# A fused selective-scan and ternary feed-forward layer on eight cores: in-projection ahead of the small products, diagonal convolution taps, moved sums and tanh

## The chip, the cores and the metric

The kernel runs on the 8 NeuronCores of one Trainium2 chip. All cores run the same program on their own part of the data, without talking to each other. The time is device microseconds of the slowest core.

## The reference

```python
x = x + _L0_xattn_ref(ctx_1024, _layernorm(x), ...)   # selective scan, gated by silu(z)
x = x + _L0_ffn_ref(_layernorm(x), w1, g1, w2, g2, w3, g3)

def _ssm_forward(hidden_states, z, ...):               # hidden_states: ctx, [4, 256, 128]
    x = einsum('ed,bld->bel', in_proj_w, hidden_states)             # 256 channels e
    xc = causal depthwise convolution of x with 4 taps per channel
    u = silu(xc + conv_b)
    x_dbl = einsum('ke,bel->bkl', x_proj_w, u)                      # dt (8), B (16), C (16)
    delta = softplus(einsum('er,brl->bel', dt_proj_w, dt_lo) + dt_proj_b)
    # per channel and state n: state = state * exp(delta * A) + delta * u * B;  y = sum_n state * C
    return (y + D * u) * silu(z)

def _linear_bit(x, w, g):
    xq = act_quant(g * x * rsqrt(mean(x * x) + 1e-8))  # round to 127 levels of the row's maximum
    wq = round(tanh(w / (mean(|w|) + 1e-8))) * arctanh(mean(|w|))   # three values
    return einsum('bsd,od->bso', xq, wq)
# ffn: h = silu(_linear_bit(x, w1, g1)) * _linear_bit(x, w2, g2);  out = _linear_bit(h, w3, g3)
```

x is [4, 256, 256], the hidden width of the feed-forward part is 1024.

## The kernel before

Each core makes 128 output rows: half of one sequence. It computes the scan over a window of 256 steps (the other half-window is zero for the first half of a sequence), with the 256 channels as two halves e = 0, 1 of 128 partitions. Everything is written by hand for the five engines, with semaphores; each engine works through its own list in order.

**Start.** SP issues the loads: `hd` (head: parameters, window of ctx and in-projection weights), `xpw`, `xr` (rows of x for silu(z)), then w1 in two chunks, w2 in two, the first chunk of w3 (L233 to L247). `sm`, 8 rows with the factors of dt, comes by ScalarE's queue (L424). TensorE first runs 6 warm-up matmuls of 512 bf16 columns on a zero tile (`keep_warm`, L269). Then L278 spreads the taps of the second channel half over the partitions (a product of 8 rows of ones with `sm`), L282 is the in-projection of half 0, L285 multiplies the low-rank factors of dt into full weights `wdt` (8 rows, both halves), and L290 is in-projection and convolution of half 1 in one: four products with weights already multiplied by a tap (`w4`, made by DVE at L689), on shifted windows. Half 0 gets its taps on DVE (L698) from PSUM, after ScalarE's L436. ScalarE copies `wdt` (L439) and makes `u` for both halves (L441, L443). L299 is delta before softplus: for each output half o, a sum over both halves of u. DVE's relu (L713), fold (L718) and the softplus steps follow.

**Scan.** For 8 pairs of states and 2 channel halves, 16 units: ScalarE makes the decays (L467, two per unit), GpSimd spreads B over diagonals (`bdiag`, L571), TensorE multiplies (`times_b`, L342), DVE scans (L751), GpSimd multiplies by C (`hc`, L606; C comes back as `crow` by way of DRAM, L250 to L254), TensorE adds up (L353). The scan into a state buffer waits until the product of three pairs before is made. In between ScalarE takes five sums of |w| (L430), DVE the sixth (L786, ahead of the first scan).

**Feed-forward.** ScalarE takes tanh of the three weights (`w_tanh`, L498: w1 in two halves, w2, w3), then turns the quantised transposes into bf16 (`xq`, L527, L530), the silus (L535), the squares (L539). DVE gates, normalises and quantises (L799 to L824), rounds the weights (`w_round`, L771: 1024 columns each), makes the hidden products (L834) and half of `hg` (L843; GpSimd the other half, L656), the maximum (L848), `hq` (L858). ScalarE rounds the second half of w3 in two passes (L521, L523) and a quarter of hq (L546). TensorE transposes (L412), ScalarE copies three of the quarters `hqt` and DVE one (L549, L863), L418 is the last product, L868 the output. Warm-up matmuls fill TensorE's two waits (14 and 16).

## Time and profile before

| | |
|---|---|
| time, median of 3 | 60.19 us (59.74 to 60.47) |
| the profiled execution | 59.97 us |
| its span, slowest core | 57.4 us (54.0 to 57.4 over the cores) |
| busy: TensorE, DVE, ScalarE, GpSimd | 83%, 70%, 72%, 47% of the span |
| bytes moved by DMA | 5.90 MB, 36.5% of 16 engines' span |

The span is from the first to the last instruction of one core; what lies between it and the time (2.6 us here) is start and end outside the program. Rows are of core 6, the slowest, where nothing else is said.

### The profile page before, as it was taken

The numbers are of one execution on the slowest core, as the hardware profiler recorded it, in microseconds if no ns is written. First come the engines' busy times: TensorE is split into PE (matmuls) and PEld (weight loads), VectorE is DVE, ScalarE is ACT, GpSimd is POOL, SyncE is SP. The second block draws the span as 40 slices with busy tenths as digits, with TensorE's granted clock in tenths as the row PEclk, the third lists the DMA queues.
The fourth block names the chain that finished last, engine by engine and source line by source line (L and its number), as shares of the span: only waits on it lengthen the run. The fifth ranks groups of instructions, "written<-read, shape, count | busy, mean of one in ns | idle before, by whom it ended". The sixth has DMA issues, their size and how long they took to land.

```text
span 57.4 us, 792 instructions; the slowest of 8 cores (54.0 to 57.4 us)
## 1 busy us (share of the span) xinstructions
PE 47.4 (83%) x218; PEld 31.5 (55%) x218; DVE 40.4 (70%) x79; ACT 41.3 (72%) x85; POOL 26.9 (47%) x57
## 2 busy tenths in 40 slices
PE   3999999999983899997999993998994095998900
PEld 1330557777951588874888881894422073445500
DVE  1000469000899999999999999997998927989430
ACT  0800126029497779999999999998999988799600
POOL 5004000000004488649999958498287606883000
PEclk9999999999999999999999999999999999999999
DMA  0694898996000089999970000000000000000002
GB/s 0 142 287 139 215 351 248 304 303 243 21 0 6 0 46 214 266 359 225 323 303 17 6 0 0 0 0 0 0 0 0 0 0 0 6 0 0 0 0 91
DMA packets 3108, 5.90 MB, mean 103 GB/s; under 512 B 392, under 2 KB 1944, under 8 KB 3104
## 3 DMA queue, kind: packets, MB, share of 16 engines
q1 hardware_dynamic: 3088, 5.83, 36.5%
q10 hardware_dynamic: 16, 0.03, 0.4%
q8 instruction: 1, 0.02, 0.1%
q14 instruction: 3, 0.02, 0.1%
HBM read 5.72 MB, written 0.14 MB: 102 GB/s over the span
## 4 chain that ended last, share of the span: by engine, by line
PE 44%; DMA 14%; ACT 13%; DVE 13%; issue 7%; POOL 4%; DVEq 0%; POOLq 0%; ACTq 0%
PE ps L342 13%; DMA crow<-c_rows 11%; ACT wraw L498 9%; PE ps L290 6%; PE ps L269 5%; PE ps L285 3%; PE ps L278 3%; PE ps L299 3%; DVE state L751 3%; DMA c_rows<-cr 2%; PE ps L353 2%; POOL hc L606 2%; DVE amax L848 2%; PE ps L282 2%; PE ps L412 2%
## 5 line engine op out<-in xcount | busy, mean ns | idle before, releaser
L751 DVE TENSOR_TENSOR_SCAN state<-decay,ps 128x512 f32<-128x512 f32 x16 | 17.9, 1195 | 0.0
L342 PE MATMUL ps<-bdiag,dut 128*128 128x256 f32 x64 | 15.5, 385 | 0.9 <-POOL bdiag L571 0.9
L467 ACT ACTIVATE decay<-ndelta,aexp 128x255 f32<-128x255 f32 x32 | 13.6, 503 | 0.0
L342 PEld LDWEIGHTS ps<-bdiag,dut 128*128 128x128 f32 x64 | 11.3, 190 | 3.1 <-POOL bdiag L571 1.5
L571 POOL TENSOR_SCALAR_AFFINE_SELECT bdiag<-bt 128x512 f32<-128x512 f32 x8 | 5.1, 642 | 13.8 <-DVE bt L777 13.1
L606 POOL TENSOR_TENSOR hc<-state,crow 128x512 f32<-128x512 f32 (+1 forms) x8 | 9.6, 1210 | 3.0 <-DVE state L751 1.7
L269 PE MATMUL ps<-warm 128*128 128x512 bf16 x36 | 9.6, 422 | 1.0 <-DVE warm L681 1.0
L269 PEld LDWEIGHTS ps<-warm 128*128 128x128 bf16 x36 | 3.7, 106 | 5.2 <-issue 1.1
L498 ACT ACTIVATE wraw<-wraw,w_inv 128x1024 f32<-128x1024 f32 (+1 forms) x4 | 6.0, 1566 | 0.2 <-DVE w_inv L765 0.2
L430 ACT ACTIVATE wq<-wraw 128x1024 bf16<-128x1024 f32 x5 | 5.3, 1054 | 0.0
L353 PE MATMUL ps<-ident,hc 128*128 128x128 f32 x32 | 4.4, 274 | 0.3 <-DVE hc L759 0.3
L353 PEld LDWEIGHTS ps<-ident,hc 128*128 128x128 f32 x32 | 3.7, 141 | 0.9 <-DVE hc L759 0.5
L689 DVE TENSOR_TENSOR w<-hd,ps 128x512 f32<-128x512 f32 x1 | 0.7, 690 | 4.7 <-PE ps L278 4.7
L713 DVE TENSOR_SCALAR relu<-ps,hd 128x256 f32<-128x256 f32 x2 | 1.0, 484 | 4.2 <-PE ps L299 4.2
L399 PE MATMUL ps<-wq,xq 128*128 128x256 bf16 x16 | 2.1, 272 | 2.1 <-ACT xq L527 1.4
L290 PE MATMUL ps<-hd,w 128*128 128x256 f32 (+3 forms) x8 | 3.8, 652 | 0.0
L436 ACT ACTIVATE xc<-ps,hd 128x256 f32<-128x256 f32 x1 | 0.6, 565 | 4.3 <-PE ps L282 4.3
L771 DVE TENSOR_SCALAR wq<-wraw 128x1024 bf16<-128x1024 f32 x5 | 3.3, 683 | 0.0
L290 PEld LDWEIGHTS ps<-hd,w 128*128 128x128 f32 x8 | 2.5, 330 | 1.2 <-issue 0.7
L399 PEld LDWEIGHTS ps<-wq,xq 128*128 128x128 bf16 x16 | 1.4, 97 | 2.7 <-issue 2.5
L299 PE MATMUL ps<-u,wdt 128*128 128x256 f32 x8 | 2.7, 493 | 0.0
L656 POOL TENSOR_TENSOR hg<-hb,g3b 128x256 f32<-128x256 f32 x2 | 1.4, 728 | 2.5 <-DVE hb L834 2.5
(131 smaller groups left out, 72.4 us busy)
## 6 DMA issues: line engine op xcount, KB each, us to landing
wraw<-w SPq DMA_DIRECT2D x6, 512.0 KB, 8.9
crow<-c_rows SPq DMA_DIRECT2D x2, 512.0 KB, 7.0
g3b<-g SPq DMA_DIRECT2D x1, 512.0 KB, 9.0
hd<-head SPq DMA_DIRECT2D x1, 277.5 KB, 3.2
xr<-x_rows SPq DMA_DIRECT2D x1, 256.0 KB, 4.8
g12b<-g SPq DMA_DIRECT2D x1, 256.0 KB, 8.6
xo<-x_own SPq DMA_DIRECT2D x1, 128.0 KB, 9.2
out<-ob SPq DMA_DIRECT2D x1, 128.0 KB, 1.9
```

Of the source, the lines that this page charges most:

```text
L269: pe.matmul(ps[:, bank, :], warm[:].broadcast_to([P, P]), warm[:].broadcast_to([P, 512]), start=True, stop=True)
L290: last = pe.matmul(ps[:, BANK_IN[1], back:WIN], w4[:, DC - 1 - back, :], ctx[:, 0:WIN - back], start=back == 0, stop=back == DC - 1)
L299: last = pe.matmul(ps[:, BANK_Y[o], 0:WIN], wdt[:, i, o * P:(o + 1) * P], u[:, i, :], start=i == 0, stop=i == NE - 1)
L342: last = pe.matmul(to[:, :, h * P:(h + 1) * P], dut[:, h, e * P:(e + 1) * P], bdiag[:, g, 2 * h:2 * h + 2, :], start=True, stop=True)
L353: last = pe.matmul(ps[:, BANK_Y[e], 0:P], hc[:, g % HBUFS, e, n, :], ident[:], start=False, stop=g == PAIRS - 1 and n == 1, is_transpose=True)
L399: last = pe.matmul(ps[:, (BANK_GATE, BANK_UP)[w][qd], 0:QH], xq[:, 2 * w + kt, :], wq[:, w, at:at + QH], start=kt == 0, stop=kt == 1)
L430: act.activation(wq[:, n, c * WC:(c + 1) * WC], wraw[:, n, c * WC:(c + 1) * WC], ACT.Abs, accum_out=wsum[:, c, n:n + 1]).then_inc(s["wabs_ ...
L467: last = act.activation(decay[:, g % ABUFS, e, n, 1:WIN], ndelta[:, e, 1:WIN], ACT.Exp, scale=aexp[:, a:a + 1])
L498: act.activation(part, part, ACT.Tanh, scale=w_inv[:, n:n + 1]).then_inc(s["wtanh_done"], 1)
L571: pool.affine_select(out=bdiag[:, g], in_=columns.unsqueeze(2).broadcast_to([P, HALVES * 2, P]), compare_op=ALU.is_equal, fill=0.0, base=0 ...
L606: pool.tensor_tensor(hc[:, g % HBUFS, 0:tiles], state[:, g % SBUFS, 0:tiles, :, own], crow[:, 2 * g:2 * g + 2].unsqueeze(1).broadcast_to([ ...
L751: dve.tensor_tensor_scan(state[:, g % SBUFS, e].rearrange("p n l -> p (n l)"), decay[:, g % ABUFS, e].rearrange("p n l -> p (n l)"), ps[:, ...
```

## The change

1. **Start.** The loads are reordered: the first chunk of w1 directly behind the head, then `xpw`, `xr` and the rest. The 8-row tap product and `w4` are gone. TensorE: 8 warm-up matmuls, in-projection of half 1, of half 0, dt weights of half 0 (8 rows), convolution of half 1 with four diagonal matrices `tdiag` as weights on the copied in-projection `xin1`, then dt weights of half 1. DVE makes the four diagonals from the identity; ScalarE copies `xin1` ahead of half 0, and `wdt` in two parts, the second behind u of half 1. The second half of the products of L299 waits for that part.
2. **Sum.** DVE's sum of |w| comes ahead of its statistics of `xr`; the two aggregations go from there to where the sum was.
3. **Feed-forward.** tanh of the third weight goes behind the squares on ScalarE. The rounding of the second half of w3 goes from ScalarE's two passes to one on DVE, the rounding of w2's second half ahead of the first hidden product, and all four `hqt` copies to ScalarE. A rounding of w1 waits only for its own half of the tanh.

```diff
-        WARM_START, WARM_FFN, WARM_DOWN = 6, 14, 16
-        HQT_ACT, HQT_DVE = (0, 1, 3), (2,)
+        WARM_START, WARM_FFN, WARM_DOWN = 8, 14, 16
...
             sp.dma_start(hd[:], head).then_inc(s["ld_head"], 16)
-            sp.dma_start(xpw[:], xproj_w).then_inc(s["ld_proj"], 16)
...
+            load_weights(0, 0)
+            sp.dma_start(xpw[:], xproj_w).then_inc(s["ld_proj"], 16)
             sp.dma_start(xr[:], x_rows.rearrange("(e p) d -> p e d", p=P)).then_inc(s["ld_rows"], 16)
-            load_weights(0, 0)
             load_weights(0, 1)
...
+            pe.wait_ge(s["ld_head"], 16)
+            pe.matmul(ps[:, BANK_IN[1], 0:WIN], hd[:, C_INW + P:C_END], ctx, start=True, stop=True
+                      ).then_inc(s["in1_done"], 1)
+            pe.matmul(ps[:, BANK_IN[0], 0:WIN], hd[:, C_INW:C_INW + P], ctx, start=True, stop=True
+                      ).then_inc(s["in0_done"], 1)
...
+                pe.matmul(ps[:, BANK_T, e * DI:(e + 1) * DI], sm[:, R_XDT + e * P:R_XDT + (e + 1) * P],
+                          sm[:, R_DTW:R_END], start=True, stop=True).then_inc(s["wdt_ps"], 1)
...
+            dt_weights(0)
+            pe.wait_ge(s["xin1_done"], 1)
             for back in range(DC):
-                last = pe.matmul(ps[:, BANK_IN[1], back:WIN], w4[:, DC - 1 - back, :], ctx[:, 0:WIN - back],
+                pe.wait_ge(s["tdiag_done"], back + 1)
+                last = pe.matmul(ps[:, BANK_CONV, back:WIN], tdiag[:, DC - 1 - back, :], xin1[:, 0:WIN - back],
                                  start=back == 0, stop=back == DC - 1)
             last.then_inc(s["conv1_done"], 1)
-
             pe.wait_ge(s["wdt_done"], 1)
+            dt_weights(1)
...
                     if o == 0:
+                        pe.wait_ge(s["wdt_done"], i + 1)
...
-            act.wait_ge(s["in_done"], 1)
+            act.wait_ge(s["in1_done"], 1)
+            act.activation(xin1[:], ps[:, BANK_IN[1], 0:WIN], ACT.Copy).then_inc(s["xin1_done"], 1)
+            act.wait_ge(s["in0_done"], 1)
...
+            copy_wdt(0)
             act.wait_ge(s["conv_tap"], DC - 1)
             act.activation(u[:, 0, :], xc[:], ACT.Silu).then_inc(s["u0_done"], 1)
             act.wait_ge(s["conv1_done"], 1)
...
+            copy_wdt(1)
...
-            for n in (1, 2):
-                w_tanh(n)
...
+            w_tanh(1)
...
-            w_round(2, 1, 1)
+            w_tanh(2)
...
-            for qd in HQT_ACT:
+            for qd in range(4):
...
-            dve.tensor_tensor(w4[:], hd[:, C_INW + P:C_END].unsqueeze(1).broadcast_to([P, DC, P]),
-                              ps[:, BANK_TAPS, :].rearrange("p (k o) -> p k o", k=DC), ALU.mult
-                              ).then_inc(s["w4_done"], 1)
+            dve.wait_ge(s["ident_ready"], 2)
+            for back in range(DC):
+                w = C_CONVW + 2 * DC - 1 - back
+                dve.tensor_scalar(tdiag[:, DC - 1 - back, :], ident[:], hd[:, w:w + 1], None, ALU.mult
+                                  ).then_inc(s["tdiag_done"], 1)
...
+            sum_abs(*DVE_SUM)
             dve.wait_ge(s["ld_rows"], 16)
             for e in range(NE):
                 dve.bn_stats(zst[:, e, :], xr[:, e, :]).then_inc(s["zst_done"], 1)
-            for e in range(NE):
-                dve.wait_ge(s["zst_done"], e + 1)
-                dve.bn_aggr(zmv[:, e, :], zst[:, e, :]).then_inc(s["zmv_done"], 1)
...
-            n, c = DVE_SUM
-            dve.wait_ge(ld_w[n][c], 16)
-            dve.tensor_reduce(wsum[:, c, n:n + 1], wraw[:, n, c * WC:(c + 1) * WC], AX, ALU.add,
-                              apply_absolute_value=True).then_inc(s["wabs_dve"], 1)
+            for e in range(NE):
+                dve.wait_ge(s["zst_done"], e + 1)
+                dve.bn_aggr(zmv[:, e, :], zst[:, e, :]).then_inc(s["zmv_done"], 1)
...
-            hidden(0)
             w_round(1, 1)
-            for qd in range(1, 4):
+            for qd in range(4):
                 hidden(qd)
...
             w_round(2, 0)
-            for qd in HQT_DVE:
...
+            w_round(2, 1)
```

## Rows read from the trace of the kernel before

**Rows 1.** Spans and mean granted TensorE clock, two of the eight cores.

```profile
core 0: 54.0 us, clock 0.968
...
core 6: 57.4 us, clock 1.000
```

**Rows 2.** Timeline, TensorE: start us, us from first start to last end, what, count.

```profile
0.98 2.74 PE L269 MATMUL ps<-warm 128*128 128x512 bf16 x6 [0.98 <-DVE warm L681]
3.68 2.07 PE L278 MATMUL ps<-sm,ones 8*128 8x512 f32 x2
5.68 1.22 PE L282 MATMUL ps<-hd 128*128 128x256 f32 x2
6.83 2.07 PE L285 MATMUL ps<-sm 8*128 8x256 f32 x4
8.83 3.76 PE L290 MATMUL ps<-hd,w 128*128 128x256 f32 x8
12.39 2.57 PE L299 MATMUL ps<-u,wdt 128*128 128x256 f32 x8
```

**Rows 3.** Two lines' instructions, durations ns min/median/max; L269 within the first 5 us.

```profile
L269 PE MATMUL ps<-warm x6: 610/634/634, 1.0 to 3.1; 128*128 128x512 bf16 x6
...
L299 PE MATMUL ps<-u,wdt x8: 379/380/641, 12.4 to 14.6; 128*128 128x256 f32 x8
```

**Rows 4.** Core 0, windows: us, busy PE, PEld, DVE, ACT, POOL, granted clock, DMA.

```profile
3.70:7.10 3.40, 3.40 (x12) 1.86 (x12) 1.64 (x3) 1.16 (x2) 0.73 (x2) 1.00 0.79 120
7.10:10.50 3.40, 3.40 (x9) 2.48 (x9) 1.36 (x6) 1.37 (x3) 0.00 (x0) 0.50 1.06 325
```

**Rows 5.** Timeline of DVE over the start.

```profile
7.60 1.51 DVE L698 SCALAR_TENSOR_TENSOR xc<-ps,hd,xc 128x255 f32<-128x255 f32 x3 [1.05 <-ACT xc L436]
9.04 0.74 DVE L705 BATCH_NORM_STATS2 zst<-xr 128x6 f32<-128x256 f32 x2
14.14 0.48 DVE L713 TENSOR_SCALAR relu<-ps,hd 128x256 f32<-128x256 f32 x1 [4.14 <-PE ps L299]
```

**Rows 6.** Timelines of DVE, ScalarE and GpSimd over the scans.

```profile
19.73 1.21 DVE L786 TENSOR_REDUCE wsum<-wraw 128x1 f32<-128x1024 f32 x1
20.86 17.88 DVE L751 TENSOR_TENSOR_SCAN state<-decay,ps 128x512 f32<-128x512 f32 x16
...
35.39 1.69 ACT L467 ACTIVATE decay<-ndelta,aexp 128x255 f32<-128x255 f32 x4
...
25.81 1.27 POOL L606 TENSOR_TENSOR hc<-state,crow 128x512 f32<-128x512 f32 x1 [2.07 <-DMA crow<-c_rows]
```

**Rows 7.** Timeline of GpSimd: the first work that waits for the head.

```profile
4.51 0.72 POOL L565 TENSOR_SCALAR ddiag<-ident,hd 128x128 f32<-128x128 f32 x2 [2.97 <-DMA hd<-head]
```

**Rows 8.** Timelines of ScalarE, DVE and GpSimd over the feed-forward part.

```profile
40.50 4.92 ACT L498 ACTIVATE wraw<-wraw,w_inv 128x1024 f32<-128x1024 f32 x3
43.79 1.88 DVE L771 TENSOR_SCALAR wq<-wraw 128x1024 bf16<-128x1024 f32 x3
45.33 0.45 ACT L527 ACTIVATE xq<-ps,negm 128x256 bf16<-128x256 f32 x1
...
47.77 1.41 POOL L656 TENSOR_TENSOR hg<-hb,g3b 128x256 f32<-128x256 f32 x2 [2.66 <-DVE hb L834]
48.52 0.75 DVE L834 TENSOR_TENSOR hb<-sg,ps 128x256 f32<-128x256 f32 x2 [0.30 <-PE ps L399]
49.29 0.71 POOL L661 TENSOR_SCALAR ms<-ssq,ccsq 128x1 f32<-128x1 f32 x1
49.98 1.22 DVE L848 TENSOR_REDUCE amax<-hg 128x1 f32<-128x1024 f32 x1
50.21 0.34 POOL L664 TENSOR_SCALAR ms<-ssq,ccsq,ms 128x1 f32<-128x1 f32 x1 [0.22 <-ACT hsq L539]
52.77 1.20 ACT L549 ACTIVATE hqt<-ps,negm 128x256 bf16<-128x256 f32 x3
```

**Rows 9.** The page's DMA issues: count, KB each, median us from issue to landing.

```profile
wraw<-w SPq DMA_DIRECT2D x6, 512.0 KB, 8.9
```

More of the change, by code:

```diff
@@ L40 @@
 C_CONVW = C_D + NE
-C_CONVB = C_CONVW + DC
+C_CONVB = C_CONVW + NE * DC
 C_DTB = C_CONVB + NE
@@ L49 @@
 R_DTW = R_XDT + DI
-R_TAPS = R_DTW + DI
-R_END = R_TAPS + DC * P
+R_END = R_DTW + DI
 BANK_IN = (0, 1)
 BANK_T = 2
-BANK_TAPS = 7
+BANK_CONV = 7
 BANK_Y = (3, 4)
@@ L108, in build @@
         ddiag = sb("ddiag", [P, NE, P])
-        w4 = sb("w4", [P, DC, P])
+        tdiag = sb("tdiag", [P, DC, P])
+        xin1 = sb("xin1", [P, WIN])
         wdt = sb("wdt", [P, NE, DI])
@@ L203, in build @@
         hg_pool hg_dve ssq_done ms_done r3_done rr3_done amax3_done am3_done rcp3_done f3max_done f3_done
-        so_done w_lifted hq_done hq_act o_done out_done""".split()
+        so_done hq_done hq_act o_done out_done""".split()
         s = {n: sem(n) for n in names}
@@ L273, in _, with dt_weights @@
             keep_warm(BANK_S, WARM_START)
-            pe.wait_ge(s["ld_small"], 16)
-            pe.wait_ge(s["ones_ready"], 1)
-            pe.matmul(ps[:, BANK_TAPS, :], ones[:], sm[:, R_TAPS:R_END], start=True, stop=True
-                      ).then_inc(s["taps_ps"], 1)
-            pe.wait_ge(s["ld_head"], 16)
-            pe.matmul(ps[:, BANK_IN[0], 0:WIN], hd[:, C_INW:C_INW + P], ctx, start=True, stop=True
-                      ).then_inc(s["in_done"], 1)
-            for e in range(NE):
-                last = pe.matmul(ps[:, BANK_T, e * DI:(e + 1) * DI], sm[:, R_XDT + e * P:R_XDT + (e + 1) * P],
-                                 sm[:, R_DTW:R_TAPS], start=True, stop=True)
-            last.then_inc(s["wdt_ps"], 1)
-            pe.wait_ge(s["w4_done"], 1)
+            pe.wait_ge(s["ld_head"], 16)
[3 more added lines that the diff above has]
+                      ).then_inc(s["in0_done"], 1)
+            def dt_weights(e):
+                pe.matmul(ps[:, BANK_T, e * DI:(e + 1) * DI], sm[:, R_XDT + e * P:R_XDT + (e + 1) * P],
+                          sm[:, R_DTW:R_END], start=True, stop=True).then_inc(s["wdt_ps"], 1)
+            pe.wait_ge(s["ld_small"], 16)
+            dt_weights(0)
+            pe.wait_ge(s["xin1_done"], 1)
             for back in range(DC):
-                last = pe.matmul(ps[:, BANK_IN[1], back:WIN], w4[:, DC - 1 - back, :], ctx[:, 0:WIN - back],
+                pe.wait_ge(s["tdiag_done"], back + 1)
+                last = pe.matmul(ps[:, BANK_CONV, back:WIN], tdiag[:, DC - 1 - back, :], xin1[:, 0:WIN - back],
                                  start=back == 0, stop=back == DC - 1)
@@ L700, in _, with sum_abs @@
                                          op1=ALU.add).then_inc(s["conv_tap"], 1)
+            def sum_abs(n, c):
+                dve.wait_ge(ld_w[n][c], 16)
+                dve.tensor_reduce(wsum[:, c, n:n + 1], wraw[:, n, c * WC:(c + 1) * WC], AX, ALU.add,
+                                  apply_absolute_value=True).then_inc(s["wabs_dve"], 1)
+            sum_abs(*DVE_SUM)
             dve.wait_ge(s["ld_rows"], 16)
@@ L705, in _ @@
                 dve.bn_stats(zst[:, e, :], xr[:, e, :]).then_inc(s["zst_done"], 1)
-            for e in range(NE):
-                dve.wait_ge(s["zst_done"], e + 1)
-                dve.bn_aggr(zmv[:, e, :], zst[:, e, :]).then_inc(s["zmv_done"], 1)
             def relu_of(e):
@@ L767, in w_round @@
             def w_round(n, part):
-                dve.wait_ge(s["wtanh_done"], n + 2)
+                dve.wait_ge(s["wtanh_done"], part + 1 if n == 0 else n + 2)
                 src, dst = to_round(n, part)
@@ L860, in _ @@
             w_round(2, 0)
-            for qd in HQT_DVE:
-                dve.wait_ge(hqt_ps[qd], 1)
-                dve.tensor_scalar(hqt[:, 2 * qd:2 * qd + 2, :].rearrange("p c t -> p (c t)"), ps[:, BANK_HQ[qd], 0:QH], MAGIC,
-                                  None, ALU.subtract).then_inc(hqt_done[qd], 1)
+            w_round(2, 1)
             dve.wait_ge(s["o_done"], 1)
@@ L884 @@
     xw, conv_w = np.asarray(L0_xattn_x_proj_w), np.asarray(L0_xattn_conv_w)
-    params = np.concatenate([tiles(L0_xattn_A_log), tiles(L0_xattn_D), conv_w[:P],
+    params = np.concatenate([tiles(L0_xattn_A_log), tiles(L0_xattn_D), tiles(conv_w),
                              tiles(L0_xattn_conv_b), tiles(L0_xattn_dt_proj_b)], axis=1)
     in_w = np.asarray(L0_xattn_in_proj_w).T
-    taps = np.zeros((DR, DC * P), np.float32)
-    taps[0] = conv_w[P:].T.reshape(-1)
     shared = {
-        "small": np.concatenate([xw[:DR], np.asarray(L0_xattn_dt_proj_w).T, taps], axis=1),
+        "small": np.concatenate([xw[:DR], np.asarray(L0_xattn_dt_proj_w).T], axis=1),
         "xproj_w": tiles(xw[DR:].T).reshape(P, NE, -1),
```

21 lines of the change are left out of this document (6 added, 15 removed).

## The prediction

> **What bounds the kernel now.** I read the cores first: eight cores run the same program, but their spans differ by up to 3.4 us, and the time goes by the slowest [rows 1]. Next comes TensorE's timeline on the slowest core, number 6, with the durations of its instructions. The column of the granted clock is to be read with care there: it says 1.00 for all of core 6, but a 512-column warm-up matmul takes 0.634 us at the start, and the matmuls of L299 go from 0.641 to 0.379 us within one group [rows 2, 3]. The first is the 1.2 GHz level, the second the 2.4 GHz level. So core 6 works at half clock until about 13.7 us. On core 0 the column shows the levels: full from 3.7 us, half from 7.1 to 10.5, full from then on [rows 4]. The start of core 0 is thus 3 us shorter, and so is its span: nearly the whole difference between the cores is clock in the first 14 us.
>
> What did TensorE do meanwhile? From 3.68 to 8.8 us it ran matmuls of 8 rows (L278, L285) with only the pair of L282 on all 128 rows between them; then eight of L290, 128 rows each, and the clock rose at the end of these [rows 2]. In between DVE waited for the clocked-down chain: its first relu starts at 14.14 us [rows 5].
>
> From that relu on everything is tied: relu to first scan 6.72 us, of which the last 1.13 is the sum of |w| at 19.73; then 16 scans without a gap, (17.88 - 1.19) / 15 = 1.11 us apart, to 38.74 [rows 5, 6]. But ScalarE is hardly behind: the four decays of the last two units start at 35.39, 0.40 apart, so the pair for scan 14 is complete at 35.39 + 0.40 + 0.49 = 36.28, and scan 14 starts at 20.86 + 14 x 1.11 = 36.43. ScalarE's slack is 0.15 us [rows 6]. In the last part ScalarE is the bound: xq (L527) waits for the end of the third weight's tanh at 45.42, while DVE, done with tq, rounds weights from 43.79 on [rows 8].
>
> **The change, step by step (slowest core, TensorE late to rise).** Start: 8 warm matmuls instead of 6 at 0.427 us (2.74 us is five steps and one duration of 0.63) end the issue at 0.98 + 8 x 0.427 = 4.40 us. The head is there at about 4.45 (the ddiag products, which wait for it, start at 4.51 [rows 7]). In-projection 1 and 0 are each two 128-row instructions: 1.15 us for the first (5.68 to 6.83 [rows 2]), 0.85 for the second, so their issue ends at 6.45 and in0 is complete at about 6.6. One dt_weights is two 8-row instructions, 0.85 at half clock; TensorE is free at about 7.25. The copy xin1 is done by then: one ScalarE pass over 256 columns, 0.45 us as L527, from 5.7 [rows 8]. The four diagonal products, at most 0.36 us each (a 128x128 product on GpSimd took 0.72 / 2 [rows 7]), end by 6.0. They are hidden behind the in-projections; without that cover they would cost 0.3.
>
> Then the clock. By 6.6 us TensorE has done 128-row matmuls for 5.6 us with one small gap. Before, core 0 rose after 2.7 us of them at the start; core 6 had 4.9 us of them from 8.83 before it rose [rows 2, 4]. I take it as risen when the convolution starts at 7.25. Its eight instructions at 2.4 GHz are 0.216 apart (half of 0.427): complete at 7.25 + 0.32 + 6 x 0.216 + 0.38 = 9.25, against 8.83 + 3.76 = 12.6 before [rows 2, 3]. Behind it, a new link: dt_weights(1) follows the convolution and copy_wdt(1) follows u1 on ScalarE. Completion of dt_weights(1) at 9.7, copy to 10.1, second dt pair at 10.15, relu at 10.15 + 0.75 = 10.9. The copy on the path costs 0.2 to 0.4 us, which is in this. Relu moves from 14.14 to 10.9: **gain 3.25 us** (3.0 with a head that lands 0.5 us later, 3.5 with an early rise).
>
> DVE must be free at 10.9. The first tap began 0.7 us after the in-projection was complete (7.60 against 5.68 + 1.22 [rows 2, 5]), so now at 7.3; the three end at 8.8, the moved sum takes 1.13 to 9.9, bn_stats 0.67 to 10.5. It is free with 0.4 us to spare, if the first chunk of w1 has landed by 8.7 and the rows by 9.8. SP now issues that chunk second, directly behind the head, ahead of xpw and xr. Relu, fold and turn_b queue behind the sum on DVE, so a late chunk delays all of them.
>
> Scans: taking the sum out and putting two bn_aggr (0.3 us) in lets the first scan start 0.8 us earlier relative to relu. ScalarE's decays do not move with it, so only its slack of 0.15 remains: **gain 0.1 us**, the rest appears as gaps before the late scans. What the shift also tightens is hc L606: it waited 2.07 us for crow [rows 6]. Store and loads of crow move with relu, but the store now falls among the weight loads. I count 0.1 us loss, between 0 and 0.7. The two terms together are nothing.
>
> Last part, on the old time scale: the tanh passes of weights 0 and 1 end at 43.43, so xq follows the transposes at 44.13 instead of 45.33. DVE's four roundings are 0.60 apart from 43.79 (1.88 for three); the fourth comes in front of hidden(0), which so starts at 46.19, and the four hidden products 0.34 apart. The fourth starts at 47.2 instead of 48.86, the two hg end at about 48.3, amax starts at 48.3 instead of 49.98: 1.6 us. The silus and up-products stay just ahead of them. The squares end at 48.4, tanh of the third weight runs 48.35 to 50.3 (L498 is 1.9 us each), under amax and the small steps; third-weight roundings on DVE come at 51.0, so its slack is 0.7 us. Given back: hqt has all four passes on ScalarE, 0.37 apart, where DVE took one: 0.3 us. So 1.3 us at most [rows 8].
>
> The small GpSimd step ms on one column took 0.71 us beside DVE's two hg, where its successor took 0.34: they hinder each other. Now GpSimd's second hg (0.73 us each) overlaps DVE's hg. If these run one after the other, amax starts 0.55 later and the gain is 0.8. I take **1.15 us**. The Trainium skill, "SBUF — State Buffer", section "Who interferes with whom", says that a DVE instruction with two SBUF inputs and a GpSimd instruction that reads SBUF exclude each other for the whole instruction. By that the last part would gain the 0.8, and the time would be 56.1; without any such hindrance it would be 55.6.
>
> Sum, against the profiled execution: 57.4 - 3.25 - 0 - 1.15 = 53.0 us of span. Around the span lie 59.97 - 57.4 = 2.6 us, unchanged: 55.6. The median of before is 0.2 above its profiled execution, so **55.8 us**. Its own range is 54.9 to 56.6: gain at start 3.0 to 3.5, crow 0 to 0.7, last part 0.8 to 1.3.
>
> **The rivals.**
> The clock rises too late on one of the eight cores (chance 0.15). For: before, the rise came at another moment on each kind of core, core 0 even fell back at 7.1 us after a stretch with 8-row work, and the new order keeps one 8-row pair and a gap at the head. Against: far more 128-row work ahead. Price: eight convolution instructions at 0.427 instead of 0.216, 1.7 us, less what overlaps: 57.4 us. That is also the case in which the reordering does not do what it says.
> DVE waits for the weights (0.10). A weight chunk took 8.9 us from issue to landing [rows 9]; from 1.25 that is 10.1, sum to 11.2, bn_stats to 11.9, relu 1.0 us late: 56.8. Against: that median is of chunks with others ahead of them.
> crow is late (0.08): the wait of 2.07 us grows by more than what the early first scan leaves over, 0.5 to 1 us: 56.6.
> Slower than before (0.03): TensorE's clock falls during the scans, since the early rise shifts everything. Core 0 did fall once, while it had work [rows 4]. A unit's four matmuls of L342 then take 1.71 instead of 0.86 us, 0.6 more than a scan; with 7 such units the gain of 4.4 is gone, with 10 the kernel is slower by over 2%, with all 16 the time is 65 us. Against: no core fell after its last rise.
> The likeliest case has 0.62, a rest of 0.02 is open.
>
> **How the numbers follow.** The range 54.8 to 57.5 takes in the first case and nearly all of the next three; about 0.15 lies outside. A measurement of this kernel can tell some 2% from no change, 1.2 us: faster means under 59.0. All cases but the last are there; for combinations of two I leave 0.05 within 2%. Faster 0.92, same 0.05, slower 0.03.
>
> **What would show it.** In the profile of after: L299-like durations of 0.38 us from the convolution on, on every core, and spans within 1 us of each other; the convolution complete at 9.3 and relu at 10.9; no wait of DVE for wraw; gaps before scans 14 and 15; xq right behind the transposes; amax 1.1 to 1.6 us nearer to the end of tq. I am wrong if one core still shows 0.63 us in the convolution, if the sum of |w| starts after 9 us, or if amax waits for GpSimd.

## The result, and the profile after

The median is 56.45 us (55.58 to 57.53 in four runs), against 60.13 us of the kernel before (59.74 to 60.47): ratio 0.928, 95% interval 0.917 to 0.940, faster. Forecast were 55.8 us, range 54.8 to 57.5. The profiled execution took 55.58 us. Here and below a median is of all executions, while a ratio leaves out slow ones (four cores behind the other four at a lower granted clock, or over 1.5% above the fastest); e4 and e8 had only such executions and so have no ratio.

Cores of the kernel after: spans, and mean granted TensorE clock.

```profile
core 0: 52.3 us, clock 0.994
...
core 2: 53.9 us, clock 0.968
...
core 5: 53.3 us, clock 1.000
```

Against [rows 1] the spread between the cores has shrunk from 3.4 to 1.6 us. The slowest is core 2, and its granted clock shows a dip (cores 6 and 7, 52.8 and 52.7 us, show one too, of which more at the end). TensorE's timeline on it answers to [rows 2]:

```profile
0.98 3.60 PE L267 MATMUL ps<-warm 128*128 128x512 bf16 x8 [0.98 <-DVE warm L681]
4.37 0.77 PE L275 MATMUL ps<-hd 128*128 128x256 f32 x2
4.97 0.59 PE L277 MATMUL ps<-hd 128*128 128x256 f32 x2
5.50 0.69 PE L282 MATMUL ps<-sm 8*128 8x256 f32 x2
6.12 1.99 PE L290 MATMUL ps<-xin,tdiag 128*128 128x256 f32 x8
...
8.66 2.11 PE L301 MATMUL ps<-u,wdt 128*128 128x256 f32 x8
```

The eight convolution products take 1.99 us where they took 3.76: the 2.4 GHz level is there from the in-projection on. On all eight cores the rise came between 3.9 and 6.6 us. The first relu starts at 9.94 us here. DVE's timeline on core 5, whose relu is the latest of the eight (10.82), answers to [rows 5]:

```profile
6.92 1.52 DVE L698 SCALAR_TENSOR_TENSOR xc<-ps,hd,xc 128x255 f32<-128x255 f32 x3 [1.82 <-ACT xc L440]
8.35 1.21 DVE L706 TENSOR_REDUCE wsum<-wraw 128x1 f32<-128x1024 f32 x1
...
10.82 0.48 DVE L717 TENSOR_SCALAR relu<-ps,hd 128x256 f32<-128x256 f32 x1 [0.60 <-PE ps L301]
```

The sum of |w| follows the taps with no wait for the weights and ends well before relu. Now the scans of core 2, from the timelines of DVE, GpSimd, TensorE and ScalarE, answering to [rows 6]. Scans and pairs are counted from 0, as in the prediction; "x5" is scans 1 to 5.

```profile
15.70 1.20 DVE L755 TENSOR_TENSOR_SCAN state<-decay,ps 128x512 f32<-128x512 f32 x1
17.09 5.67 DVE L755 TENSOR_TENSOR_SCAN state<-decay,ps 128x512 f32<-128x512 f32 x5 [0.19 <-PE ps L344]
23.78 3.44 DVE L755 TENSOR_TENSOR_SCAN state<-decay,ps 128x512 f32<-128x512 f32 x3 [1.02 <-POOL hc L606]
28.18 8.05 DVE L755 TENSOR_TENSOR_SCAN state<-decay,ps 128x512 f32<-128x512 f32 x7 [0.95 <-ACT decay L477]
...
22.39 1.26 POOL L606 TENSOR_TENSOR hc<-state,crow 128x512 f32<-128x512 f32 x1 [2.83 <-DMA crow<-c_rows]
...
24.29 1.23 PE L344 MATMUL ps<-bdiag,dut 128*128 128x256 f32 x4 [1.91 <-POOL bdiag L571]
...
26.17 3.96 PE L344 MATMUL ps<-bdiag,dut 128*128 128x256 f32 x12
...
25.92 1.69 ACT L477 ACTIVATE decay<-ndelta,aexp 128x255 f32<-128x255 f32 x4
```

Two gaps stand there that before did not have. The first (1.02 us, ahead of scan 6) is the wait for crow: `hc` of pair 0 starts at 22.39 us, and scan 6 needs its buffer. The second (0.95 us, ahead of scan 9) needs another view. Its windows on core 2 (us, then busy time of PE, PEld (TensorE's weight loads), DVE, ACT, POOL, granted clock, DMA):

```profile
21.70:25.20 3.50, 1.59 (x8) 1.07 (x7) 2.48 (x3) 3.50 (x9) 2.81 (x3) 1.00 1.01 237
25.20:28.60 3.40, 3.40 (x12) 2.81 (x10) 2.45 (x3) 3.40 (x9) 3.40 (x5) 0.50 0.78 189
```

The clock was at full from 4.7 us to here, and is again from 28.6 on. GpSimd makes `bdiag` of pair 4 behind that late `hc`, so TensorE stands idle for 1.91 us. Then its clock falls to the 1.2 GHz level for 3.4 us, and the product for scan 9 comes late. The row of scan 9 names "decay", but the decays of that time end at 25.92 + 1.69 = 27.61 us, well ahead of 28.18. The product for scan 9 is the first four of the twelve of L344 from 26.17 on; at half clock they are 0.427 apart and the last takes 0.63, so it is complete at 28.08. A scan waits for several semaphores, and here the wrong one is named.

The feed-forward part of core 2, answering to [rows 8] (timelines of DVE, ScalarE and GpSimd):

```profile
41.56 0.47 ACT L527 ACTIVATE xq<-ps,negm 128x256 bf16<-128x256 f32 x1 [0.61 <-PE ps L390]
43.62 1.46 DVE L837 TENSOR_TENSOR hb<-sg,ps 128x256 f32<-128x256 f32 x4
45.00 1.40 DVE L845 TENSOR_TENSOR hg<-hb,g3b 128x256 f32<-128x256 f32 x2
45.21 0.90 POOL L656 TENSOR_TENSOR hg<-hb,g3b 128x256 f32<-128x256 f32 x1
46.43 1.22 DVE L850 TENSOR_REDUCE amax<-hg 128x1 f32<-128x1024 f32 x1
...
49.20 1.57 ACT L549 ACTIVATE hqt<-ps,negm 128x256 bf16<-128x256 f32 x4 [0.34 <-PE ps L414]
```

`xq` waits for its transposes alone, the four hidden products are 0.34 us apart. (`tq`, named below, is the quantised input of this part; its end on DVE is the point from which the part is measured.) Put together for the slowest core of either profiled execution:

| us | before, core 6 | predicted | after, core 2 |
|---|---|---|---|
| to the first relu | 14.14 | 10.9 | 9.94 |
| relu to the end of the scans | 24.60 | 24.6 | 26.29 |
| end of the scans to the end of the last DVE step | 16.27 | 15.1 | 15.50 |
| from there to the end of the span | 2.4 | 2.4 | 2.1 |
| around the span | 2.6 | 2.6 | 1.7 |
| time | 59.97 | 55.6 | 55.58 |

The last row agrees to 0.02 us, by luck: three rows above it are off by 0.9 to 1.7 us, with opposite signs.

### The profile page after: what moved, and what is told of

It reads as the page before. It is cut to its first block, busy times and chain, and to the rows that moved or that the text cites. A ratio compares the mean times of both kernels' runs of the same rounds, so it can differ in the third digit from the quotient of the medians.

```text
span 53.9 us, 799 instructions; the slowest of 8 cores (52.3 to 53.9 us)
## 1 busy us (share of the span) xinstructions
PE 45.0 (84%) x220; PEld 30.7 (57%) x220; DVE 41.9 (78%) x81; ACT 40.3 (75%) x86; POOL 26.6 (49%) x57
## 4 chain that ended last, share of the span: by engine, by line
PE 47%; DVE 18%; DMA 18%; ACT 4%; POOL 4%; issue 4%; DVEq 0%; POOLq 0%
PE ps L344 16%; DMA crow<-c_rows 14%; PE ps L355 7%; PE ps L267 7%; DMA c_rows<-cr 4%; PE ps L290 4%; PE ps L420 3%; DVE hg L845 2%; POOL hc L606 2%; DVE hb L837 2%; PE ps L282 2%; DVE amax L850 2%; PE ps L301 2%; PE ps L401 2%; PE ps L414 2%
## 5 line engine op out<-in xcount | busy, mean ns | idle before, releaser
L755 DVE TENSOR_TENSOR_SCAN state<-decay,ps 128x512 f32<-128x512 f32 x16 | 18.4, 1203 | 2.2 <-POOL hc L606 1.0
L344 PE MATMUL ps<-bdiag,dut 128*128 128x256 f32 x64 | 16.7, 407 | 2.5 <-POOL bdiag L571 2.5
L344 PEld LDWEIGHTS ps<-bdiag,dut 128*128 128x128 f32 x64 | 12.5, 206 | 4.7 <-POOL bdiag L571 3.1
L267 PE MATMUL ps<-warm 128*128 128x512 bf16 x38 | 10.5, 434 | 1.0 <-DVE warm L681 1.0
L775 DVE TENSOR_SCALAR wq<-wraw 128x1024 bf16<-128x1024 f32 x6 | 3.8, 681 | 0.0
L690 DVE TENSOR_SCALAR tdiag<-ident,hd 128x128 f32<-128x128 f32 x4 | 1.0, 319 | 3.1 <-DMA hd<-head 3.1
L698 DVE SCALAR_TENSOR_TENSOR xc<-ps,hd,xc 128x255 f32<-128x255 f32 (+2 forms) x3 | 1.4, 482 | 1.1 <-ACT xc L440 1.0
L565 POOL TENSOR_SCALAR ddiag<-ident,hd 128x128 f32<-128x128 f32 x2 | 0.8, 405 | 2.8 <-DMA hd<-head 2.8
L301 PE MATMUL ps<-u,wdt 128*128 128x256 f32 x8 | 2.1, 406 | 0.0
## 6 DMA issues: line engine op xcount, KB each, us to landing
g3b<-g SPq DMA_DIRECT2D x1, 512.0 KB, 10.8
g12b<-g SPq DMA_DIRECT2D x1, 256.0 KB, 10.4
```

The source lines that it names most:

```text
L267: pe.matmul(ps[:, bank, :], warm[:].broadcast_to([P, P]), warm[:].broadcast_to([P, 512]), start=True, stop=True)
L301: last = pe.matmul(ps[:, BANK_Y[o], 0:WIN], wdt[:, i, o * P:(o + 1) * P], u[:, i, :], start=i == 0, stop=i == NE - 1)
L344: last = pe.matmul(to[:, :, h * P:(h + 1) * P], dut[:, h, e * P:(e + 1) * P], bdiag[:, g, 2 * h:2 * h + 2, :], start=True, stop=True)
L755: dve.tensor_tensor_scan(state[:, g % SBUFS, e].rearrange("p n l -> p (n l)"), decay[:, g % ABUFS, e].rearrange("p n l -> p (n l)"), ps[:, ...
L775: dve.tensor_scalar(dst, src, MAGIC, MAGIC, ALU.add, ALU.subtract).then_inc(wq_done[n][part], 1)
```

## The experiments

All are edits of the kernel after. e5 and e9 to e11 have the moved sum put back.

**e1: without the feed-forward part.** tanh, roundings and hqt copies as before, start and sum as after.

```diff
+            for n in (1, 2):
+                w_tanh(n)
...
-            w_tanh(2)
+            w_round(2, 1, 1)
```

> The kernel after with only its feed-forward part put back (tanh of the third weight ahead of xq, ScalarE's two rounding passes, one hqt copy on DVE). If the feed-forward part is worth what the two traces show (end of scans to output 16.27 us before, 15.51 after), the time is 0.75 us above the kernel after, ratio to before 0.94. Rival: the last part is worth the 1.15 us of the prediction and something else gave it back: then from end of scans to output this kernel shows 16.6 us.

Median 56.18 us (55.95 to 56.89), ratio 0.935 (0.927 to 0.942). From the end of the scans to the last DVE step the undisturbed cores took 16.2 to 16.3 us; after has 15.5 to 15.7. The part is thus worth 0.7 us on each undisturbed core. The median, expected 0.75 us above the kernel after, came 0.27 below it, so the times do not show the gain. Two things can hide it. The scans differ from execution to execution: in this profiled one core 6 had `hc` at 22.68 us, idle times of 1.34 and 1.27 us ahead of scans 6 and 9 and half clock from 25.1 us. And two other cores were at half clock from 33.0 us, but lost at most 0.3 us by it (16.5 and 16.2 us from the end of the scans to the last DVE step), where the kernel with the new part loses 1.0 to 1.4 (e4 below: 16.4 and 16.6 against 15.2 to 15.4): ScalarE's tanh passes, which bound the old part, covered it.

**e2: crow with the queue to itself.** The first chunk of w3 is issued behind crow, and each half of crow is awaited ahead of the next load.

```diff
-            load_weights(2, 0)
...
+                sp.wait_ge(ld_c[c], 16)
+            load_weights(2, 0)
             load_weights(2, 1)
```

> The kernel after, with the third weight's first chunk taken out of the queue ahead of the store of C, each half of crow awaited before the next load is issued, and the third weight behind them. Theory (crow is late, TensorE idles, its clock falls): the first hc waits no longer for crow on any core, scans 6 and 9 lose their gaps, no core shows half clock during the scans after 20 us, spans fall to 52 to 53 us, ratio to before 0.89 to 0.91. Rival (the clock falls of itself, crow is hidden): hc earlier, but half clock between 20 and 30 us remains on some core and the time stays at 0.928. A cost could appear: the third weight's sums on ScalarE wait for their chunk if it lands after 28 us.

Median 60.58 us (59.23 to 61.81), ratio 1.010 (1.005 to 1.016): the whole gain is gone. The half of it that I had right: `hc` started at 19.9 to 20.9 us, and the gaps ahead of scans 6 and 9 were gone. The other half the expectation had named without a size: the load of w3 now comes too late. Waits and windows of core 7:

```profile
PE ps L378 <- issue: 3.3, 1, 3.3
...
ACT wq L432 <- DMA wraw<-w: 1.5, 1, 1.5
```

```profile
30.00:33.40 3.40, 0.58 (x3) 0.18 (x1) 1.69 (x3) 3.40 (x7) 1.26 (x1) 1.00 0.75 183
33.80:37.20 3.40, 3.34 (x12) 2.90 (x13) 2.06 (x3) 3.37 (x12) 2.57 (x6) 0.50 0.08 31
37.20:40.60 3.40, 3.40 (x17) 3.40 (x17) 1.39 (x3) 2.15 (x3) 0.76 (x5) 0.50 0.00 0
```

ScalarE's sum waits 1.5 us for the weights, and its decays stand behind it. The product of the sums (L378) stands in TensorE's list ahead of the last products, so TensorE idles 3.3 us, and then runs at half clock for 6.8 us. The four cores with L378 waits of 3.0 to 3.8 us have spans of 56.5 to 57.9; the others, with 0.9 to 1.6, have 52.9 to 54.1. Core 7 loses 2.8 us in the scans (27.3 us from relu to their end) and 1.7 between there and the end of tq (6.85). The gap ahead of scan 12, behind ScalarE's wait, is 1.71 us of it; 1.04 ahead of scan 15 and the 1.7 at the end fall into the stretch at half clock. So the stall itself is the smaller part of the price.

**e3: TensorE kept at work while `bdiag` is late.** Ten warm-up matmuls ahead of B product 8.

```diff
             for k in range(len(UNITS)):
+                if k == 8:
+                    keep_warm(BANK_T, 10)
                 times_b(k)
```

> The kernel after with 10 warm-up matmuls (2.2 us at full clock) ahead of the ninth B product, where TensorE waits for bdiag behind crow. Theory: crow is as late as before, so the gap of up to 1.1 us before scan 6 stays, but TensorE's clock no longer falls between 20 and 30 us, and the gap of 1.0 us before scan 9 is gone: worst core 0.6 to 1 us shorter. Rival (fall does not depend on what TensorE does there): core with half clock at 25 us as before and both gaps.

Median 55.64 us (55.35, 55.62, 55.66, and one of 60.02), ratio without that one 0.925 (0.918 to 0.933). No core's clock fell after 20 us. Core 5 is the case to look at, since its crow was late (`hc` at 22.22 us): its scans, and its windows.

```profile
23.62 11.42 DVE L757 TENSOR_TENSOR_SCAN state<-decay,ps 128x512 f32<-128x512 f32 x10 [0.54 <-POOL hc L608]
```

```profile
21.70:25.10 3.40, 3.40 (x17) 2.07 (x16) 2.86 (x4) 3.40 (x9) 2.88 (x3) 1.00 1.03 236
25.10:28.50 3.40, 3.40 (x20) 2.99 (x19) 3.32 (x4) 3.40 (x8) 3.40 (x5) 1.00 0.62 189
```

The gap ahead of scan 6 stays (0.54 us, it is crow's), the one ahead of scan 9 is gone but for 0.2. That separates the two: the first is the wait itself, the second is what the clock adds to it. Two cores of other runs say the same without a filler. On core 5 of e4 and core 3 of e12 crow was equally late, and TensorE stood idle for 2.07 and 2.08 us; the first kept its clock, the second fell to half at 25.4 us. DVE's scans on the one and on the other:

```profile
24.66 11.22 DVE L755 TENSOR_TENSOR_SCAN state<-decay,ps 128x512 f32<-128x512 f32 x10 [1.19 <-POOL hc L606]
...
24.17 3.44 DVE L755 TENSOR_TENSOR_SCAN state<-decay,ps 128x512 f32<-128x512 f32 x3 [1.20 <-POOL hc L606]
28.71 7.90 DVE L755 TENSOR_TENSOR_SCAN state<-decay,ps 128x512 f32<-128x512 f32 x7 [1.10 <-ACT decay L477]
```

The gap ahead of scan 6 is the same on both, the one ahead of scan 9 stands only on the core whose clock fell. From relu to the end of the scans it took 26.5 us against 25.2, and 24.5 where crow was early: 0.7 us is the price of this wait, 1.2 that of the clock. The filler isn't free: where crow was early it stood in the way (0.6 us ahead of scan 8 on core 0).

The execution of 60.02 us is the profiled one, and shows what I had priced at 1.7 us as a rival. TensorE on its core 7:

```profile
0.98 3.60 PE L267 MATMUL ps<-warm 128*128 128x512 bf16 x8 [0.98 <-DVE warm L683]
5.17 1.22 PE L275 MATMUL ps<-hd 128*128 128x256 f32 x2 [0.59 <-DMA hd<-head]
...
8.32 3.76 PE L290 MATMUL ps<-xin,tdiag 128*128 128x256 f32 x8
```

The head landed late, TensorE waited 0.59 us behind its warm-ups, and the clock rose only at 16.6 us. relu starts at 15.27 instead of about 10.5, the span is 58.2 us where the other seven cores have 52.7 to 53.6. The filler comes at 28 us on this core and has no part in it. One execution of e12, 59.71 us, has one core at 57.9 us beside seven at 53.3 to 54.8, which looks like the same, but no trace of it was kept.

**e4: one `hg` on GpSimd instead of two** (so DVE makes three).

```diff
-HG_POOL = 2
+HG_POOL = 1
```

> The kernel after with one quarter of hg on GpSimd instead of two; DVE makes three. If the two engines hinder each other (DVE's second hg took 0.94 us instead of 0.42 beside GpSimd's 0.90), DVE's three take 0.42 us each, 0.34 apart, and the maximum starts 0.3 us nearer to the end of tq (4.8 instead of 5.13 us) although DVE has one operation more. Rival (no hindrance, the 0.94 is chance): the maximum starts no earlier, rather 0.2 us later. The time itself moves by less than the runs tell.

Median 55.92 us (55.03 to 56.21). `amax` starts 4.95 us after the end of tq on core 0, against 5.13 to 5.15 in after: a gain of 0.19 us where 0.3 were expected. DVE's and GpSimd's rows on core 0:

```profile
43.45 0.73 POOL L656 TENSOR_TENSOR hg<-hb,g3b 128x256 f32<-128x256 f32 x1 [2.00 <-DVE hb L837]
...
43.92 1.21 DVE L845 TENSOR_TENSOR hg<-hb,g3b 128x256 f32<-128x256 f32 x3
```

Three `hg` in 1.21 us are faster than two in 1.40 beside a GpSimd `hg`, which itself took 0.90 there and 0.73 here. The profile of core 2 shows a second place for the clock to fall (TensorE's timeline, then the window behind it):

```profile
31.93 0.58 PE L378 MATMUL ps<-wsum,mean_of 128*128 128x3 f32 x4 [1.64 <-issue]
```

```profile
33.00:36.40 3.40, 3.40 (x17) 3.12 (x16) 2.61 (x4) 3.13 (x11) 2.99 (x10) 0.50 0.00 0
```

L378 waits 1.64 us for the sums; from 1.1 us after its start the clock is at half for 3.4 us, over the last products and the sums of the scan. From the end of the scans to the end of tq core 2 took 6.4 us, an undisturbed core 5.1: 1.3 us, and a span of 54.5 where core 0 has 52.5.

**e5: the sum and the aggregations back in their old places.**

```diff
-            sum_abs(*DVE_SUM)
             dve.wait_ge(s["ld_rows"], 16)
...
+            sum_abs(*DVE_SUM)
             for k in range(len(UNITS)):
```

> The kernel after with the sum of |w| and the two aggregations put back to where they stood before. Theory: ScalarE sets the end of the scans, so DVE's earlier first scan brought nothing; put back, relu to first scan is 6.7 us instead of 5.8, the gaps before scans 12 and 14 are gone, relu to end of scans stays at 24.5 to 24.6 us on undisturbed cores, and TensorE waits less at L378 for ScalarE's last sum (1.6 us in one profile, now 0.9 or less), so that no core shows half clock at 33 us. Time equal or 0.3 us shorter than the kernel after. Rival (the moved sum is worth its 0.8 us): end of scans and time 0.8 us later.

Median 55.17 us (55.01 to 55.33), ratio 0.9215 (0.917 to 0.926): the lowest median of all. DVE on core 2:

```profile
16.09 1.21 DVE L706 TENSOR_REDUCE wsum<-wraw 128x1 f32<-128x1024 f32 x1
17.22 17.88 DVE L757 TENSOR_TENSOR_SCAN state<-decay,ps 128x512 f32<-128x512 f32 x16
```

Sixteen scans without a gap, 24.6 us from relu to their end, as before. The moved sum had made that 24.5 us on a clean core, so 0.1 us was all it brought, as predicted. What it cost: L378 waited 1.0 us at most here against up to 1.6 in after, and no core's clock fell after 20 us. crow was late here too on some cores: 3 and 5 had gaps of 0.32 and 0.27 us ahead of scan 6 and an idle TensorE for 1.80 and 1.75 us, but kept the clock.

**e6: the product of the sums one place later.**

```diff
-        Z_AFTER, MEANS_AFTER = 5, 14
+        Z_AFTER, MEANS_AFTER = 5, 15
```

> The kernel after with the product of the sums (L378) one unit later on TensorE, behind the last B product instead of ahead of it. Theory: TensorE no longer idles 0.7 to 1.6 us for ScalarE's last sum with a B product queued behind; no half clock at 33 us, end of scans to end of tq 5.1 us on every core (6.4 where the clock fell there). Median 0.2 to 0.5 us below the kernel after. Rival: ScalarE's scales wait longer for the product and the tanh starts later; then end of scans to tanh grows and the time with it.

Median 55.9 us (54.98 to 56.56), ratio 0.921 (0.915 to 0.928). L378 waits 0.7 us at most, and no core fell at 33 us. The other place stays open: in the profiled execution, the slowest of the five, core 7 had `hc` at 23.02 us and this behind it.

```profile
22.40:25.80 3.40, 1.34 (x7) 0.87 (x6) 2.23 (x3) 3.40 (x9) 2.78 (x3) 1.00 1.03 328
25.80:29.20 3.40, 3.40 (x12) 2.84 (x11) 2.47 (x3) 3.40 (x9) 3.40 (x5) 0.51 0.54 196
```

**e7: both 8-row products ahead of the in-projections.** The same instructions, in another order.

```diff
             keep_warm(BANK_T, WARM_START)
+            dt_weights(0)
+            dt_weights(1)
             pe.wait_ge(s["ld_head"], 16)
```

> The kernel after with both 8-row dt products moved ahead of the in-projections. They need 2.1 us at half clock there and the head is in by 4.5, so by work alone, at an unchanged moment of the rise, relu comes 1.1 us later (2.1 us added at the front, 1.0 taken away behind). Theory (8-row work does not raise the clock and takes the place of work that does): on the cores that have not risen by 4.4 us the convolution runs at 0.43 us a step and relu comes 2.5 to 4 us later than in the kernel after, time 58.5 to 60. Rival (any matmul raises it): relu 11.5 us at most, time 57.5.

Median 57.48 us (56.74 to 57.58), ratio 0.957 (0.949 to 0.966). On six cores relu came at 10.4 to 10.8 us. On cores 1 and 4 the clock rose at 9.4 us, and relu came at 12.61. TensorE on core 1:

```profile
0.98 3.59 PE L267 MATMUL ps<-warm 128*128 128x512 bf16 x8 [0.98 <-DVE warm L680]
4.50 2.07 PE L276 MATMUL ps<-sm 8*128 8x256 f32 x4
6.50 1.22 PE L283 MATMUL ps<-hd 128*128 128x256 f32 x2
```

TensorE has no idle time to speak of from 0.98 us on, and at 6.50 us its clock is still low: the two products of L283 take 1.22 us, where those of L275 in after took 0.77. On the other six cores the rise came at 3.8 to 4.9 us; in after, four of the eight rose at 5.6 to 6.6, and here none did between 4.9 and 9.4. The time is the rival's 57.5 us, but the relu of 12.61 is 1.1 us later than its 11.5, and the late rise behind it is the theory's. So 8-row work between warm-up and in-projection delays the rise, though on two cores only, and the time stays below the 58.5 to 60 us that the theory gave.

**e8: six warm-up matmuls, as before.**

```diff
-        WARM_START, WARM_FFN, WARM_DOWN = 8, 14, 16
+        WARM_START, WARM_FFN, WARM_DOWN = 6, 14, 16
```

> The kernel after with 6 warm-up matmuls as before. TensorE then has nothing to do from 3.5 us until the head at 4.5. No work is added, so by work alone the time is the same. Theory (unbroken 128-row work up to the in-projections is what brings the rise ahead of the convolution): some cores rise only after 8 us, the slowest relu comes at 12.5 us or later, time 57.5 to 59. Rival (the reordering alone does it, the two extra matmuls do nothing): slowest relu 10.9, time 56.4.

Median 60.07 us (59.82 to 61.3), against 59.90 of the kernel before beside it: without the two warm-ups nothing of the gain is left. That is more than the 57.5 to 59 us expected, and the rival's 56.4 is out. TensorE on core 0:

```profile
0.98 2.74 PE L267 MATMUL ps<-warm 128*128 128x512 bf16 x6 [0.98 <-DVE warm L681]
4.80 1.22 PE L275 MATMUL ps<-hd 128*128 128x256 f32 x2 [1.07 <-DMA hd<-head]
...
7.95 3.76 PE L290 MATMUL ps<-xin,tdiag 128*128 128x256 f32 x8
```

There the rise came at 17.2 us and relu at 14.90, later than before; on core 4 at 16.3 and 14.58, on core 7 at 10.4 and 12.56; on the other five at 4.1 to 5.9, with relu at 9.6 to 10.2. The difference is again which of the eight cores gets there, and the time goes by the slowest. The reverse was not run: the kernel before with eight warm-ups. So that the warm-ups are needed is shown; that they would do it without the new order is not.

**e9: three in one.** Sum back, product of the sums as in e6, one `hg` on GpSimd (the edits of e4, e5, e6).

> The kernel with the sum put back (55.17 us, ratio 0.9215), the product of the sums behind the last B product, and one quarter of hg on GpSimd. Theory: hg is worth 0.2 us (start of the maximum 4.95 instead of 5.13 us behind the end of tq), the other two only take TensorE's idle stretch of 0.9 to 1.0 us at L378 away: time 54.9 to 55.1, ratio 0.918, and no core with half clock at 33 us. Rival: the late product makes ScalarE's tanh late: then the time is 55.3 or more.

Median 55.34 us (54.46 to 56.65), ratio 0.914 (0.905 to 0.923), spans 52.0 to 52.8 us in the profiled execution (55.04 us). The median lies above the expected 54.9 to 55.1, `amax` came 4.95 us behind tq as expected, and no core had half clock at 33 us. It is the lowest ratio, but not to be told from e5's: the intervals overlap and the single times scatter more. What makes them scatter was not seen.

**e10: crow ahead of w3's first chunk,** on e5, with nothing awaited.

```diff
-            load_weights(2, 0)
...
                        c_rows ... partition_broadcast(P)).then_inc(ld_c[c], 16)
+            load_weights(2, 0)
             load_weights(2, 1)
```

> The kernel with the sum put back, and the first chunk of the third weight issued behind the two halves of crow instead of ahead of the store of C; nothing is awaited. Theory (0.5 MB less ahead of C's store and of crow): the store lands 0.3 to 0.7 us earlier, hc begins at 21.5 us or earlier instead of up to 23.2, the gaps before scan 6 and any half clock at 25 us are gone, time 54.9 to 55.1. Rival (what delays crow is the traffic behind it, which grows): hc as late as before or later, and ScalarE waits for the chunk before its fourth or fifth sum, time 55.5 or more.

Median 55.6 us (54.95 to 55.99), ratio 0.924 (0.918 to 0.929). That is the rival's time, and crow is no earlier: `hc` starts at 20.3 to 22.6 us, where 21.5 or earlier was expected. GpSimd and DVE on core 1:

```profile
22.51 1.28 POOL L605 TENSOR_TENSOR hc<-state,crow 128x512 f32<-128x512 f32 x1 [1.70 <-DVE state L756]
...
17.93 17.88 DVE L756 TENSOR_TENSOR_SCAN state<-decay,ps 128x512 f32<-128x512 f32 x16
```

The first row names the scan, but scans 0 and 1, which the first `hc` needs, are done at 17.93 + 1.11 + 1.20 = 20.2 us; crow, issued at 15.5, landed 6.9 us later, at 22.4. Again the wrong one of two waits is named. On five of the eight cores `hc` started right behind crow's landing. From issue to landing the first half of crow took 3.9 to 7.2 us, against 3.8 to 7.7 in e5, so its place ahead of w3's chunk did not speed it up. No core had a gap ahead of scan 6, but e5's two were small (0.32 and 0.27 us), and there is no gain in time.

**e11: ten warm-ups,** on e5.

```diff
-        WARM_START, WARM_FFN, WARM_DOWN = 8, 14, 16
+        WARM_START, WARM_FFN, WARM_DOWN = 10, 14, 16
```

> The kernel with the sum put back and 10 warm-up matmuls instead of 8. Theory: on a core that has not risen by 4.4 us the in-projections begin 0.8 us later and the rise comes no earlier than before, so its relu comes up to 0.8 us later: worst relu 11.3 to 11.8, time 55.4 to 55.9; cores with an early rise lose at most 0.4. In exchange no core is without work until a late head. Rival (more warm-up, earlier rise): time 55.0 or less.

Median 55.65 us (55.23 to 56.39), ratio 0.9265 (0.922 to 0.931). The latest relu is at 11.41 us. It was expected at 11.3 to 11.8, and is 11.07 in e5 and 11.21 in e10. Two more than eight bring nothing that eight did not; what they cost is not clear of noise (0.5 us above e5 with overlapping intervals, and level with e10, which has eight).

**e12: the kernel after, unchanged,** with more runs.

> The kernel after, unchanged, once more in five rounds, since its four times spread from 55.58 to 57.53 us and the kernel with the sum put back stayed within 55.01 to 55.33. Theory (the moved sum leaves TensorE idle at L378 and some core's clock falls at 33 us in most executions; crow adds falls at 25 us): median 55.9 to 56.5, spread above 1 us, worst core of most executions with a granted clock of 0.96 to 0.97. Rival (the difference to the kernel with the sum put back is chance): median 55.2 to 55.5, spread under 0.5 us.

Median 56.42 us (55.85 to 56.63, one of 59.71), ratio 0.937 (0.930 to 0.944), which does not overlap with e5's 0.917 to 0.926. The scans of core 5:

```profile
24.36 3.64 DVE L755 TENSOR_TENSOR_SCAN state<-decay,ps 128x512 f32<-128x512 f32 x3 [1.61 <-POOL hc L606]
29.07 7.89 DVE L755 TENSOR_TENSOR_SCAN state<-decay,ps 128x512 f32<-128x512 f32 x7 [1.08 <-PE ps L344]
```

Crow late, TensorE idle for 2.5 us, and half clock from 25.2 us; the same on core 3. Spans 54.7 and 54.4, the other six 52.6 to 53.5. Over all profiled executions, the clock fell between 20 us and the last products of the scans on 9 of 48 cores in the six kernels that have the moved sum, eight warm-ups and crow's old place (after, e1, e4, e6, e7, e12; none of the nine in e7), on 4 of 8 in e8, on 6 of 8 in e2, on 0 of 32 in the four that have the sum back (e5, e9, e10, e11), and on 0 of 8 in e3 with its filler. The idle times say why: TensorE stood idle for 1.6 us or more during the scans on 18 of those 48 cores, and on 2 of the 32.

## Why the prediction was right, and where it missed

**The clock and the start: as forecast.** The rise was forecast for 7.25 us at the latest and came at 6.6 or before; the latest relu is at 10.82 against 10.9, and DVE waited neither for weights nor behind its sum. The spans differ by 1.6 us, where I had said 1. e8 and e7 bear out the cause: with six warm-ups nothing is left of the gain, and 8-row products in front of the in-projections delay the rise on two cores. How the gain divides between the two extra warm-ups and the new order is open; e7 gives one part of the order, 1.0 us of median (57.48 against 56.45).

**Late rise: right as a rival, mis-sized as a price.** "Eight convolution instructions at 0.427 instead of 0.216, 1.7 us, less what overlaps" counts one group. With a clock that low, both in-projections, both 8-row pairs and L301 run at half pace as well, and the wait for the head that starts it comes on top: relu 15.27 instead of some 10.5 (e3, core 7), 4.6 us of span. One execution in four of e3 had it, and at 60.02 us it lies far outside my range.

**Scans: the step that failed.** "Gain 0.1 us" for the moved sum is confirmed (24.5 against 24.6 us on a clean core; idle times ahead of scans 1, 12 and 14, where I had said 14 and 15). "I count 0.1 us loss, between 0 and 0.7" for crow, with the clock at nothing beside it, is where the sum failed: on the slowest core relu to the end of the scans took 1.69 us more. Two things are in it. The gap ahead of scan 6 was 1.02 us: the first scan had come 0.96 us nearer to relu (5.76 instead of 6.72), and `hc` 0.78 us later after relu (12.45 instead of 11.67). I had both the rival "crow is late" and its price of 0.5 to 1 us, but at a chance of 0.08; idle times ahead of scan 6 were there on three of eight cores in one profiled execution and on seven in the other. The gap ahead of scan 9 is the one that I did not see: behind an idle time TensorE's clock can fall (here 1.91 us idle, then 3.4 at half clock). I had weighed a fall of the clock, as a mishap of cores that are at work, and written that no core fell after its last rise. e3 takes away the idle time and with it the second gap, not the first; e2 makes the idle time longer and gets 6.8 us of half clock. By the two cores compared under e3 the clock is 1.2 us of the 1.69: that is the term that I had put at nothing. The rest, 0.5 us, is crow's own, inside the 0 to 0.7 though not the 0.1.

**Last part: 1.15 us forecast, 0.76 measured.** The first hidden product came 2.32 us after the end of tq, the sum's own number, and the four 0.34 us apart. `amax` came 5.13 us after it, against 6.11 before: 0.98 us gained, where I had 1.1 to 1.6. hqt gave 0.27 back, as said (0.3). What was mis-sized is the choice between the two bounds: DVE's two `hg` beside the one of GpSimd took 1.40 us, and by e4's rows the same engine makes three in 1.21. That is nearly one behind the other, so the lower bound of 0.8 was the right one (0.76 is even just below it). The Trainium skill, "SBUF — State Buffer", section "Who interferes with whom", says that a DVE instruction with two SBUF inputs contends with a GpSimd instruction that reads SBUF, and that the shared ports are an exclusive lock; by that rule the part gains 0.8 us, and the measurement sides with it.

**Around the span: 2.6 us forecast, 1.7 measured** (1.7 and 1.8 in e12 and e5). I had taken the 2.6 from one execution. In the others of the kernel before that stood beside the experiments it is 1.7 to 2.9, with a median of 2.2 us, so the number was high, and carried over as if it were fixed. Some 0.5 us of real difference are left; what lies there is outside the records, and the cause is open. Without this, the profiled execution would have come 0.9 us above its forecast; so the miss in the scans was hidden by it.

**The median.** 56.45 is 0.65 above the forecast and inside the range. (My terms, gain at start 3.0 to 3.5, crow 0 to 0.7, last part 0.8 to 1.3, add up to 55.3 to 57.0, not to the 54.9 to 56.6 that I wrote.) The medians of e5 (55.17) and e12 (56.42) put all of that and more to the moved sum: it brings 0.1 us on a clean core, and costs 1.0 to 2.5 on the cores whose clock then falls (two cores of e1 aside, with the old feed-forward part), at least one in each profiled execution of after, e1, e4, e6 and e12. Why crow lands late on one core and not on its neighbour (`hc` from 19.78 to 22.57 us within one execution) was not settled; e10 changed its place in the queue and did not change how late it came.

**What to leave out of the change.** With the sum left where it was, the rest of the change gives 55.17 us. That is 4.7 us below the kernel before beside it (59.90). Of this the feed-forward part is 0.7 us per core (e1), which leaves some 4 us for the start, an estimate from the two; the moved sum is worth less than nothing. The start was not taken out as a whole; its two extra warm-ups alone decide 3.6 us (60.07 of e8 against 56.42 of e12).

## What to carry to other kernels

Order the head of a kernel so that TensorE goes from warm-up into its real 128-row work without a gap, put work of few rows behind it, and look at every core and several executions, since one core with a late head can lose it all. A wait on TensorE is priced by the idle time plus what the clock takes afterwards: 1 us of slack given away on another engine for 0.1 us of gain turned into 1.8 to 2.5 us here. Before taking work off an engine ahead of a pipeline, ask which buffer or transfer had been covered by it. And where a row names what ended a wait for several things, check when each of them was done: scan 9 of after and `hc` of e10 were both put down to the wrong one.
